# Down products of a quantised feed-forward: from one block per batch to a pipeline two chunks behind

## What was changed

The down products of a chunk run two chunks behind its gate and up products. The four tiles of a batch add up side by side in two banks (two tiles of 256 columns in each of banks 4 and 5), where before a tile took one of the two banks at a time. A new semaphore, `eaten`, tells ScalarE that a chunk of `fT` is free. On VectorE the norm goes in two halves of two tiles, each step for both tiles, in chunks 1 and 2 of the next batch; on GpSimd rstd goes in pairs behind chunks 2 and 3; ScalarE normalises in chunks 3 and 4. The turned input and the value products of attention 1 in batch 1 move one chunk later, and a fill of `v_aug1` covers half of its columns.

```diff
--- before.py
+++ after.py
@@ -508,8 +508,8 @@
         zeroed = signal("zeroed")
 
         xf_tr, xf_hi, xf_lo = signal("xf_tr"), signal("xf_hi"), signal("xf_lo")
-        gated, upped, silued, fused, f_hi, f_lo, down, scaled = (
-            signal(s) for s in ("gated", "upped", "silued", "fused", "f_hi", "f_lo", "down", "scaled"))
+        gated, upped, silued, fused, f_hi, f_lo, eaten, down, scaled = (
+            signal(s) for s in ("gated", "upped", "silued", "fused", "f_hi", "f_lo", "eaten", "down", "scaled"))
         summed, stated, var_done, rstd_done, normed = (staged(n, TT, TT, TT) for n in ("summed", "stated", "var", "rstd", "normed"))
         rstd_put = staged("rstd_put", 2 * TT, 2 * TT, 2 * TT)
         logits, logit_kept = signal("logits"), signal("logit_kept")
@@ -895,9 +895,6 @@
                 if b == 1:
                     for t in range(TT - NT, TT):
                         rstd_of(0, t)
-                if b >= 1:
-                    for t in range((b - 1) * NT, b * NT - 1):
-                        rstd_of(1, t)
                 for m in range(NI):
                     if b == 0 and m == 3:
                         rstd_of(0, TT - NT - 2)
@@ -907,14 +904,15 @@
                     if b == 0 and m in (4, 6):
                         o_low(0, 4 + m // 2)
                     down_low(b * NI + m)
-                    if b >= 1 and m == 0:
-                        rstd_of(1, b * NT - 1)
+                    if b >= 1 and m in (2, 3):
+                        rstd_of(1, (b - 1) * NT + 2 * m - 4)
+                        rstd_of(1, (b - 1) * NT + 2 * m - 3)
                     if b == 1:
                         if m == 0:
                             pool.wait_ge(*proj[0].ge(TT // 2))
                         if m < 4:
                             at = slice(m * V_BATCHES, (m + 1) * V_BATCHES)
-                            pool.memset(v_aug1[:, at, :, :], 1.0).then_inc(zeroed.sem, 1)
+                            pool.memset(v_aug1[:, at, :, HD:2 * HD], 1.0).then_inc(zeroed.sem, 1)
                         if m == 4:
                             pool.wait_ge(*pv[0].ge(N_PARTS[0] * ALL_G))
                             prepare_queries(0)
@@ -1223,14 +1221,18 @@
             def down_high(n):
 
                 act.wait_ge(*fused.ge(n + 1))
-                if n >= NI and n % NI == 0:
+                if n >= NI and n % NI == NI - 1:
                     act.wait_ge(*down.ge(NT * (n // NI)))
+                elif n >= NI:
+                    act.wait_ge(*eaten.ge((NI - 1) * (n // NI - 1) + n % NI + 1))
                 act.activation(fT[:, 0, n % NI, :], fuse_sb[:, n % 2, :], ACT.Copy).then_inc(f_hi.sem, 1)
 
             for b in range(B):
                 for m in range(NI):
                     n = b * NI + m
                     silu(n)
+                    if n >= 1:
+                        down_high(n - 1)
                     if b == 1 and m < 2:
                         norm(0, TT - NT + 2 * m)
                         norm(0, TT - NT + 2 * m + 1)
@@ -1238,17 +1240,9 @@
                         ffn_high(2 * NT + 2 * m - 4, 4 + m)
                     if b == 2 and m in (1, 2):
                         ffn_high(3 * NT + 2 * m - 2, 8 - m)
-                    if b >= 1 and m == 1:
-                        norm(1, (b - 1) * NT)
-                        norm(1, (b - 1) * NT + 1)
-                        down_high(n - 1)
-                        norm(1, (b - 1) * NT + 2)
-                        down_high(n)
-                        norm(1, (b - 1) * NT + 3)
-                    elif b == 0 and m >= 1:
-                        down_high(n - 1)
-                    elif b >= 1 and m >= 3:
-                        down_high(n - 1)
+                    if b >= 1 and m in (3, 4):
+                        norm(1, (b - 1) * NT + 2 * m - 6)
+                        norm(1, (b - 1) * NT + 2 * m - 5)
                     if b == 0:
                         if m in (3, 5):
                             o_high(0, 6 + m // 4)
@@ -1258,11 +1252,13 @@
                             norm(0, TT - NT - 2)
                             norm(0, TT - NT - 1)
                     if b == 1:
-                        if m in (4, 5):
-                            head_high(1, 2 * m - 8, 2 + m)
-                        if m in (6, 7):
-                            v_copy1(2 * m - 12, 13 - m)
+                        if m in (5, 6):
+                            head_high(1, 2 * m - 10, 1 + m)
+                        if m == 7:
+                            v_copy1(0, 7)
                     if b == 2:
+                        if m == 0:
+                            v_copy1(2, 6)
                         if m in (2, 4, 6):
                             block_out(1, m // 2 - 1, (7, 6, 7)[m // 2 - 1])
                         if m in (5, 7):
@@ -1273,7 +1269,7 @@
                             block_out(1, 3, 6)
                         if m == 4:
                             block_high(1, 3)
-                down_high(b * NI + NI - 1)
+            down_high(ALL_I - 1)
             load_table(1, ACT.Exp)
             for t in range(TT - NT, TT):
                 norm(1, t)
@@ -1490,16 +1486,8 @@
 
             def norm(i, t, bank):
 
-                side = 0 if i == 1 else t % 2
-                y = ps[:, bank, side * C:(side + 1) * C]
-                if i == 1:
-                    dve.wait_ge(*down.ge(t + 1))
-                    dve.tensor_tensor(out=y_tmp[:, t % 2, :], in0=y, in1=sd_sb[:], op=ALU.mult).then_inc(scaled.sem, 1)
-                    dve.wait_ge(*scaled.ge(t + 1))
-                    y = y_tmp[:, t % 2, :]
-                else:
-                    dve.wait_ge(*proj[i // 2].ge(t // 2 + 1))
-                dve.tensor_tensor(out=x_tile(t), in0=y, in1=x_tile(t), op=ALU.add).then_inc(summed[i].sem, 1)
+                dve.wait_ge(*proj[i // 2].ge(t // 2 + 1))
+                dve.tensor_tensor(out=x_tile(t), in0=ps[:, bank, t % 2 * C:(t % 2 + 1) * C], in1=x_tile(t), op=ALU.add).then_inc(summed[i].sem, 1)
                 dve.wait_ge(*summed[i].ge(t + 1))
                 dve.bn_stats(out=stats[:, t, :], in_=x_tile(t)).then_inc(stated[i].sem, 1)
                 dve.wait_ge(*stated[i].ge(t + 1))
@@ -1600,10 +1588,22 @@
                 dve.scalar_tensor_tensor(out=fuse_sb[:, n % 2, :], in0=ps[:, 2 + n % 2, :], scalar=su_sb[:, n % NI:n % NI + 1],
                                          in1=gate_sb[:, n % 2, :], op0=ALU.mult, op1=ALU.mult).then_inc(fused.sem, 1)
 
-            def second_norm(b):
-
-                for t in range(b * NT, (b + 1) * NT):
-                    norm(1, t, 4 + t % 2)
+            def second_norm(b, half):
+
+                t = b * NT + 2 * half
+                for n in (t, t + 1):
+                    dve.wait_ge(*down.ge(t + 2))
+                    dve.tensor_tensor(out=y_tmp[:, n % 2, :], in0=ps[:, 4 + half, n % 2 * C:(n % 2 + 1) * C], in1=sd_sb[:],
+                                      op=ALU.mult).then_inc(scaled.sem, 1)
+                for n in (t, t + 1):
+                    dve.wait_ge(*scaled.ge(n + 1))
+                    dve.tensor_tensor(out=x_tile(n), in0=y_tmp[:, n % 2, :], in1=x_tile(n), op=ALU.add).then_inc(summed[1].sem, 1)
+                for n in (t, t + 1):
+                    dve.wait_ge(*summed[1].ge(n + 1))
+                    dve.bn_stats(out=stats[:, n, :], in_=x_tile(n)).then_inc(stated[1].sem, 1)
+                for n in (t, t + 1):
+                    dve.wait_ge(*stated[1].ge(n + 1))
+                    dve.bn_aggr(out=mv[:, n, :], in_=stats[:, n, :]).then_inc(var_done[1].sem, 1)
 
             last = TT - NT
             for b in range(B):
@@ -1625,15 +1625,16 @@
                     if b == 1 and m < 2:
                         norm(0, last + 2 * m, 6 + m)
                         norm(0, last + 2 * m + 1, 6 + m)
-                    if b >= 1 and m == 1:
-                        second_norm(b - 1)
-                    if b == 1 and m in (4, 5):
-                        head_low(1, 2 * m - 8, 2 + m)
+                    if b >= 1 and m in (1, 2):
+                        second_norm(b - 1, m - 1)
+                    if b == 1 and m in (5, 6):
+                        head_low(1, 2 * m - 10, 1 + m)
                     if b == 2 and m in (4, 6):
                         rope(1, m // 2 - 2)
                     if b == 3 and m in (0, 3):
                         rope(1, 2 + m // 3)
-            second_norm(B - 1)
+            second_norm(B - 1, 0)
+            second_norm(B - 1, 1)
             dve.wait_ge(made.sem, MADE)
 
             for s in range(STEPS_OF_ATTENTION):
@@ -2133,23 +2134,23 @@
                                             start=(part + k == 0), stop=(part == 1 and k == KC - 1))
                     ins.then_inc(sig.sem, 1)
 
-            def downward(b):
-
-                for t in range(b * NT, (b + 1) * NT):
-                    if t >= 2:
-                        pe.wait_ge(*scaled.ge(t - 1))
-                    elif t == 0:
```

(47 more changed lines are left out.)

## The computation

```python
def _layernorm(x, axis=-1, eps=1e-05):
    m = jnp.mean(x, axis=axis, keepdims=True)
    v = jnp.var(x, axis=axis, keepdims=True)
    return (x - m) / jnp.sqrt(v + eps)
...
# HIDDEN 256, INTER 1024, int8 weights
def _L0_ffn_ref(x, w_gate, w_up, w_down, s_gate, s_up, s_down):
    def _qmatmul(x, w_int8, scale):
        y = jnp.einsum('bsh,ho->bso', x, w_int8.astype(x.dtype))
        return y * scale
    gate = jax.nn.silu(_qmatmul(x, w_gate, s_gate))
    up = _qmatmul(x, w_up, s_up)
    fuse = gate * up
    return _qmatmul(fuse, w_down, s_down)
...
x = _layernorm(x + _L0_attn_ref(...))   # windowed attention, 16 heads
x = _layernorm(x + _L0_ffn_ref(...))    # this stage
x = _layernorm(x + _L1_attn_ref(...))   # causal attention, 16 heads
x = _layernorm(x + _L1_ffn_ref(...))    # 16 experts, top 2, and a shared one
```

## Where the time went without the edit

| | before |
|---|---|
| median of 3 runs | 869.66 us (867.98 to 871.37) |
| span of the profiled execution | 859.3 us |
| TensorE busy (matmul) | 700.1 us, 81% |
| VectorE busy | 515.7 us, 60% |
| GpSimd busy | 495.2 us, 58% |
| ScalarE busy | 445.1 us, 52% |
| first to last start of a down product | 259.6 to 362.7 us |

### Its profile

How to read it: one execution, slowest core, us unless ns; L and a number is a source line. 1 busy time by engine, 2 the same in 40 slices (tenths; PEclk the granted TensorE clock), 3 DMA queues, 4 the chain that set the end, 5 groups by cost and what they waited for, 6 DMA issues and landing times.

```text
span 859.3 us, 13816 instructions
## 1 busy us (share of the span) xinstructions
PE 700.1 (81%) x4513; PEld 514.4 (60%) x4513; DVE 515.7 (60%) x1202; ACT 445.1 (52%) x928; POOL 495.2 (58%) x732
## 2 busy tenths in 40 slices
PE   5379888898888988788988979879766676899967
PEld 3356555565567867655654656545444565789946
DVE  3665666576275534575565754774444774699925
ACT  4265665555655465347576467545444422467514
POOL 6867778776687677846266356475384540245520
PEclk9599999798999999999999999997696778899989
DMA  5894444451260001534626434684365211244463
GB/s 188 219 246 121 141 130 121 138 127 51 75 111 1 1 26 74 126 71 137 159 62 188 130 77 135 177 195 114 86 209 135 74 56 31 77 139 153 153 218 113
DMA packets 55885, 102.82 MB, mean 120 GB/s; under 512 B 9796, under 2 KB 23880, under 8 KB 54696
## 3 DMA queue, kind: packets, MB, share of 16 engines
q1 hardware_dynamic: 42928, 73.09, 31.5%
q0 software_dynamic: 8416, 23.30, 9.2%
q10 hardware_dynamic: 4472, 5.54, 1.9%
HBM read 49.60 MB, written 45.01 MB: 110 GB/s over the span
## 4 chain that ended last, share of the span: by engine, by line
PE 46%; POOL 18%; DVE 13%; ACT 10%; issue 8%; DMA 3%; SPq 1%; ACTq 0%; POOLq 0%; DVEq 0%
PE ps L2024 6%; PE ps L1988 5%; PE ps L2421 4%; PE ps L2007 4%; PE ps L1872 4%; PE ps L1893 3%; POOL fT L885 3%; PE ps L2003 3%; PE ps L2438 3%; DVE negmax L1468 3%; POOL rstd L819 2%; DMA den<-turned_o 2%; POOL prob L835 2%; DVE den L1476 2%; ACT prob L1128 2%
## 5 line engine op out<-in xcount | busy, mean ns | idle before, releaser
L1468 DVE TENSOR_REDUCE negmax<-ps 128x2 fp32r<-128x512 f32 (+4 forms) x304 | 187.2, 626 | 142.3 <-PE ps L1988 138.8
L1988 PE MATMUL ps<-kT,qT 127*128 127x192 f32 (+5 forms) x512 | 162.6, 387 | 0.0
L1128 ACT ACTIVATE prob<-ps 128x512 f32<-128x512 f32 (+1 forms) x192 | 96.3, 524 | 94.3 <-PE ps L2007 92.9
L835 POOL TENSOR_SCALAR_AFFINE_SELECT prob<-prob 128x512 f32<-128x512 f32 (+1 forms) x192 | 113.7, 620 | 0.0
L1988 PEld LDWEIGHTS ps<-kT,qT 127*128 127x128 f32 (+1 forms) x512 | 100.2, 210 | 2.8
L2007 PE MATMUL ps<-qT,kT 128*128 128x512 f32 (+3 forms) x256 | 82.4, 370 | 16.1 <-ACT prob L1128 15.2
L1124 ACT ACTIVATE prob<-ps 128x384 f32<-128x384 f32 (+1 forms) x128 | 66.7, 543 | 54.5 <-PE ps L2003 52.6
L2024 PE MATMUL ps<-prob,v_aug 128*32 128x256 f32 (+4 forms) x1024 | 85.2, 443 | 8.8 <-POOL prob L835 8.8
L1003 POOL DMA_INDIRECT token_y<-ys_sb,y_row x47 | 45.0, 958 | 70.2 <-DVE ys_sb L1827 69.6
L2007 PEld LDWEIGHTS ps<-qT,kT 128*128 128x128 f32 x256 | 47.4, 201 | 54.4 <-ACT prob L1128 35.9
L1141 ACT ACTIVATE x_all<-x_all,shift,rstd 128x256 f32<-128x256 f32 x48 | 28.8, 600 | 83.8 <-POOL shift L822 83.8
(11 more groups left out here) (238 smaller groups left out, 1627.3 us busy)
## 6 DMA issues: line engine op xcount, KB each, us to landing
stack_q<-hi_sb SPq DMA_DIRECT2D x16, 512.0 KB, 3.3
turned_o<-oT SPq DMA_DIRECT2D x32, 256.0 KB, 2.1
stack_k<-hi_sb SPq DMA_DIRECT2D x12, 512.0 KB, 4.0
qT<-stack_q SPq DMA_DIRECT2D x16, 384.0 KB, 4.6
qT<-stack_q SPq DMA_DIRECT2D x32, 192.0 KB, 4.5
kT<-stack_k SPq DMA_DIRECT2D x32, 192.0 KB, 4.9
xs_sb<-slot_x SPq DMA_DIRECT2D x47, 129.0 KB, 2.1
w_sb<-in_w POOLq DMA_DIRECT2D x16, 352.0 KB, 3.3
```

Source lines behind the costliest of these rows:

```text
L835: ins = pool.affine_select(out=sel, in_=sel, compare_op=ALU.is_ge, fill=0.0, base=base, pattern=[[0, GH], [sign, hi_q - lo_q]], channel_mu ...
L1128: act.activation(prob1[:, part % PROB_BUFS, i % GH, 0:cols], ps[:, 2 + n % 2, 0:cols], ACT.Exp, scale=SCALE).then_inc(exped[1].sem, 1)
L1468: dve.tensor_reduce(out=negmax[:, g % 2, t, j * m:(j + 1) * m], in_=ps[:, k % 2, 0:m * n].rearrange("p (h n) -> p h n", n=n), axis=AX.X, o ...
L1988: ins = pe.matmul(dst[:, jj, :], qT[l][r][0:RAW_ROWS[l], k if l == 0 else k % 2, t * P:(t + 1) * P], kT0[r][0:RAW_ROWS[0], k0:k0 + n] if l ...
```

## Measured

The kernel now needs 0.98% more time.

The changed kernel takes 879.5 us against 871.28 us for the one before (medians, 18 runs each). The ratio is 1.0098, with a 95% interval of 1.0069 to 1.0127: about 8.5 us slower, where 9.3 us faster was forecast.

A forecast was written before the change was run, and what follows sets the result against it. In the first feed-forward stage no engine was taken as full for long; TensorE, the busiest, had 108 of 130 us of products. Terms: -3 - 4.5 - 2.5 - 1.3 + 2 = -9.3 us, giving 860.5 us, range 854 to 869.

The forecast's parts named there:

- About 2 us of new waits: First feed-forward stage: rstd pairs and rotary work falling between two split chunks cost about 2 us against the gain.
- The rival of the forecast: Batch boundaries: GpSimd's rstd pairs, rotary products and split (over 6 us) stall TensorE longer, about 875 us; slower: chance 0.09.
- 10 us come back round the batch boundaries: First feed-forward stage: spreading down products and splitting before rstd regains 3 us in batch 1, 4.5 in 2, 2.5 in 3.
- The end comes 1.3 us sooner: Stage end: 16 down products remain of 50 (6.17 us), but VectorE does four tiles in a row; 1.3 us off.

## Afterwards

### Why the forecast of a gain was wrong

**The main cause.** The kernel got slower by 8.5 us, and about half of that is shown to come from one place: the norms in ScalarE's program. GpSimd computes two rstd values directly behind the split of chunk 2, and again behind that of chunk 3. ScalarE works in order, and holds the two norms that need exactly these values ahead of the silu and the high part that the next split needs. It stood 2.73 and 0.73 us at one such pair, and there splits followed each other by 5.8 us; over chunks 3 and 4 of the three batches the distances were 5.8 to 8.6 us. With ScalarE's norms one chunk later, and nothing else altered, its stand at the twelve norms that lie between high parts (four a batch) fell from 25.3 to 3.7 us, batches 1 to 3 took 100.6 us and not 107.3, and the ratio to the kernel before went from 1.0098 (1.0069 to 1.0127) to 1.0049 (1.0010 to 1.0088). These two intervals overlap. The same edit was clear of noise on another kernel, the one before with only the new order of GpSimd and ScalarE and the down products still in a block: 1.0251 (1.0220 to 1.0283) went to 1.0118 (1.0051 to 1.0184).

**"About 2 us of new waits": the step that failed most.** The forecast counted the rstd pairs as extra GpSimd work between two splits. It did not follow ScalarE's program, where the norms sit between two high parts, so that a late rstd holds up not the norm alone but all behind it. Moving these norms alone was worth 6.7 us of the stage. The trace before had the warning: in it ScalarE already stood 20.7 us at these norms, in chunk 1 of batches 1 to 3. The change moved them to chunks 3 and 4 and left each pair directly behind its rstd. The rival of the forecast, a pile of rstd, rotary work and a split on GpSimd, pointed the right way, with half of the mechanism.

**"10 us come back round the batch boundaries": they did not.** The high parts of chunks 0 to 2 of the three batches came 21.9 us closer together, but that stretch had also handed on most of its down products, rstd and norms, and chunks 3 and 4 took 27.9 us more. Batches 1 to 3 hold the same number of down products in both kernels, 192, so their sum is the fair measure: 100.4 us before and 107.3 us after. Even with ScalarE's norms one chunk later it was 100.6 us: chunks 0 to 4 were then 7.4 us shorter than before the change, and chunks 5 to 7 were 7.6 us longer. What sets the pace in those last chunks stays open. Given the new order, the pipelined down products are better than the block, by 13 us (1.0251 with the block, 1.0098 without), but no kernel with them was faster than the kernel before.

**"The end comes 1.3 us sooner": it came 0.4 us sooner.** Before, 9.6 us passed from the end of the last split (356.83) to the first high part of attention 1 (366.45). After, the chain reads:

```profile
370.58 0.76 PE ps L2148 x4
371.36 0.75 DVE y_tmp L1596 x2
...
379.00 0.28 POOL shift L822
...
379.81 0.58 ACT xh L1044
```

That is 9.2 us, from 370.58 to 379.81. VectorE can start behind 4 products in place of 50, but the four rstd values, which used to hide behind the products tile by tile, now stand in a row on GpSimd: 5.5 us from 373.82 to the end of the last at 379.28. The terms of the forecast did not give its 1.3 us either: of 6.2 us, 16 products (about 1.8 us) and three more tiles on VectorE (4.5 us) leave nothing.

**Batch 0 and the clock were not in the sum.** The 48 down products that left the end of the stage now fall in batch 0, whose last high part came 3.4 us later (27.5, 24.1), against the 0.4 us that the end gave. With three chunks of distance between a chunk and its down products, 40 fell there and it came 1.0 us later than before (25.1). So the 10.0 us of the stage are 3.4 in batch 0, 6.9 in batches 1 to 3, and 0.4 back at the end (rounded). TensorE also lost more to its low clock. From the first gate product to the first high part of attention 1, summed over slices of 1 us: before 136.1 us, of them 19.4 idle and 5.0 lost to the low clock (busy time times one minus the granted clock); after 146.0 us, 22.4 idle and 12.5 lost. The remainder is 111.7 and 111.1 us, the same work. So TensorE's own account shows 7.5 of the 10.0 us as clock. It is an account of where the time appears, not of what sets it: with twelve extra matmuls in the 3.5 us stand of batch 1 (on top of the later norms) the clock stayed up there and the chunks right behind came 2.7 us sooner, and the kernel was no faster: 1.0062 (1.0031 to 1.0094) against 1.0049 (1.0010 to 1.0088).

**TensorE's order was not the main cause.** With the down products three chunks behind, TensorE's waits ahead of down products, for the low part of a chunk and for the banks they add up in, fell from 18.7 to 13.7 us and the kernel stayed at 1.0085 (1.0042 to 1.0127). With the first two down products of a batch one chunk later, the wait for the banks fell from 6.1 to 0.3 us, that for low parts rose from 12.6 to 18.9 us, and the ratio was 1.0104 (1.0045 to 1.0163).

**What stays open.** With the norms later the kernel is still 4.2 us behind the kernel before. In its trace the stage is 3.2 us longer than before: 3.3 in batch 0, 0.2 in batches 1 to 3, and 0.4 back at the end (rounded). Taking the down products out of batch 0 alone was not tried, so that share is read from traces and not shown by a run. Within batches 1 to 3 the forecast gain is missing. The chain shows one candidate in batch 3, GpSimd's work in a row ahead of a split, behind a pair of rstd values:

```profile
343.07 1.27 POOL rope_sb L787
344.33 1.22 POOL swap_sb L789
345.55 1.22 POOL lo_sb L797
346.77 1.69 POOL fT L885
...
348.50 2.07 PE ps L2148 x8
```

TensorE stood 4.96 us there. Moving the rotary work or the rstd pair apart was not tried, so this too is argued, not shown.

### What to carry to other kernels

When work is spread out, follow each engine's program in order: a consumer placed directly behind its producer on another engine turns two parallel engines into one chain, and holds up whatever stands behind it. Put such a consumer one step later: here that was worth some 4 us in one kernel and 11.5 us in another. Before moving a dense block of TensorE work, look for what it covered and for where its products go: here the 50 products at the end had covered three of four rstd values, and the products that left it stand in batch 0, which took 3.4 us longer. A sum by engine load does not show this; write down the order of instructions of every engine round one boundary, and follow one value through it.

### What was not expected of the hardware

TensorE's clock fell to half behind single stands in a stage in which TensorE is busy for 85% of the time (123.7 of 146.0 us). In the timeline of the changed kernel (start us, us, instruction, idle before it and its releaser):

```profile
276.16 3.78 PE L2148 MATMUL ps<-wd_sb,fT 128*128 128x256 f32 x16 [3.55 <-DVE y_tmp L1596]
...
309.21 2.05 PE L2148 MATMUL ps<-wd_sb,fT 128*128 128x256 f32 x16
```

The same 16 products took 3.78 us behind a stand of 3.55 us and 2.05 us behind other matmuls; the granted clock in 276 to 280 us was 0.50, that is 1.2 of 2.4 GHz, and 1.00 from 284 us on. The Trainium skill (TensorE: Matmul & The Clock Gate, section What's actually happening) states that an idle array falls to 1.2 GHz; the granted clock here agrees, and with matmuls put in the stand it stayed at 1.00. This stand of 3.55 us thus cost TensorE about three quarters of its length once more: 1.7 us on these 16 products and about 1 us on the eight behind them (2.9 us where they take 1.85). The kernel pays that only where TensorE sets the pace; filling the stand did not make it faster (1.0062 against 1.0049).
